# A GpSimd fill behind each gather: one word, or six rows of the slot gathered next

**Profile.** How to read it: one execution, slowest core, us unless ns; L and a number is a source line. 1 busy time by engine, 2 the same in 40 slices (tenths; PEclk the granted TensorE clock), 3 DMA queues, 4 the chain that set the end, 5 groups by cost and what they waited for, 6 DMA issues and landing times.

```text
span 16370.3 us, 99111 instructions
## 1 busy us (share of the span) xinstructions
PE 5288.3 (32%) x25608; PEld 2602.0 (16%) x25608; DVE 6380.6 (39%) x22280; ACT 2414.5 (15%) x3237; POOL 9813.4 (60%) x16484
## 2 busy tenths in 40 slices
PE   7883032650146103372023600448113350010000
PEld 3342010320123001131011300113002120000000
DVE  4654531454423443164432444225442245205400
ACT  3431011230013001131001300124000120000000
POOL 0003878118873687704887288750688728888887
PEclk8886565775557556586555755668555675555555
DMA  2110020100020002010002001201001200000000
GB/s 34 25 28 8 12 37 12 28 8 16 17 33 7 11 13 39 11 26 11 16 18 32 6 12 19 33 15 21 12 16 22 27 6 12 17 15 12 16 13 13
DMA packets 439186, 296.87 MB, mean 18 GB/s; under 512 B 190700, under 2 KB 400044, under 8 KB 438380
## 3 DMA queue, kind: packets, MB, share of 16 engines
q1 hardware_dynamic: 175032, 154.61, 5.8%
q0 software_dynamic: 262144, 134.74, 5.6%
q10 hardware_dynamic: 1440, 1.18, 0.0%
HBM read 204.96 MB, written 6.72 MB: 13 GB/s over the span
## 4 chain that ended last, share of the span: by engine, by line
DVE 21%; PE 21%; issue 21%; another core or an unknown queue 17%; POOL 15%; ACT 2%; DMA 1%; SPq 0%; ACTq 0%; DVEq 0%; PEldq 0%; POOLq 0%; PEld 0%
POOL got L179 11%; PE ps L1393 4%; PE ps L1376 3%; PE ps L1341 3%; DVE a_part L1495 3%; POOL nudge L187 2%; DVE p_topi L1645 1%; DVE ps L1658 1%; DVE p_topi L1649 1%; DVE p_rest L1642 1%; DVE ps L1660 1%; DVE p_first L1662 1%; PE ps L590 1%; PE ps L477 1%
## 5 line engine op out<-in xcount | busy, mean ns | idle before, releaser
L179 POOL DMA_INDIRECT got<-in_L_ffn_expert_v,expert x8192 | 7848.9, 958 | 6004.3 <-DVE expert L1701 4256.4
L1495 DVE TENSOR_REDUCE a_part<-ps 128x1 f32<-128x512 f32 (+3 forms) x2304 | 1380.2, 640 | 1765.3 <-remote 1141.6
L1442 ACT ACTIVATE a_ex<-ps 128x1024 f32<-128x1024 f32 (+2 forms) x1408 | 1322.8, 965 | 2876.5 <-remote 1783.1
L1341 PE MATMUL ps<-a_ka,a_qa 96*128 96x512 bf16 (+11 forms) x3584 | 1092.1, 388 | 1541.6 <-DVE a_part L1495 623.0
L187 POOL MEMSET nudge<- 128x1 f32 x7612 | 888.6, 117 | 498.7 <-remote 388.0
L1763 PE MATMUL ps<-ident,merged 128*128 128x128 f32 x128 | 34.7, 389 | 3419.0 <-DMA p_lnb<-in_L_ffn_ln_b 1978.5
L1376 PE MATMUL ps<-a_qa,a_ka 99*128 99x512 bf16 (+12 forms) x3584 | 935.1, 358 | 351.4 <-issue 172.6
L1601 PE MATMUL ps<-p_keys,p_hT 32*128 32x256 f32 x1024 | 123.5, 623 | 2648.8 <-ACT p_score L1621 1470.0
L1393 PE MATMUL ps<-a_ex,a_va 128*32 128x512 f32 (+3 forms) x5632 | 804.6, 647 | 73.3 <-ACT a_ex L1442 61.6
L1341 PEld LDWEIGHTS ps<-a_ka,a_qa 96*128 96x128 bf16 (+3 forms) x3584 | 342.6, 106 | 2219.7 <-DVE a_part L1495 959.2
L1630 ACT ACTIVATE wt<-wt 128x128 f32<-128x128 f32 x64 | 19.8, 309 | 4548.3 <-DVE wt L1688 3831.4
(11 more groups left out here) (319 smaller groups left out, 10158.9 us busy)
## 6 DMA issues: line engine op xcount, KB each, us to landing
got<-in_L_ffn_expert_v,expert POOLq DMA_INDIRECT x8192
a_qa<-a_parts SPq DMA_DIRECT2D x288, 128.0 KB
a_ka<-a_parts SPq DMA_DIRECT2D x288, 128.0 KB
e_w<-in_L_ffn_W SPq DMA_DIRECT2D x64, 128.0 KB
e_w<-in_L_ffn_W SPq DMA_DIRECT2D x8, 1024.0 KB
p_wi<-in_L_ffn_W_inT SPq DMA_DIRECT2D x12, 256.0 KB
p_wo<-in_L_ffn_W_outT SPq DMA_DIRECT2D x12, 256.0 KB
x<-in_L_attn_x SPq DMA_DIRECT2D x2, 1024.0 KB
```

Source lines behind the costliest of these rows:

```text
L179: pool.indirect_dma_start(self.got[slot][:, j, :], None, self.a["L3_ffn_expert_v"], bass.IndirectOffsetOnAxis(self.expert[:, i, col:col + ...
L1341: last = pe.matmul(bank[:, c0:c1], qa[0:rows, h, qt * P:(qt + 1) * P], ka[0:rows, h, ch * HALF + c0:ch * HALF + c1], start=True, stop=True)
L1442: act.activation(ex[:, 2 * (n // 2 % 2) + pair, :, 0:width], ps[:, 2 * (n % 2):2 * (n % 2) + 2, 0:width], ACT.Exp, scale=0.25).then_inc(s[ ...
L1495: dve.tensor_reduce(dst, bank, AX.X, ALU.max).then_inc(s["freed"], 1)
```

**Timings so far.**

| | before |
|---|---|
| median of the timed runs | 13126.23 us |
| span of the profiled execution | 16370.3 us |
| busy GpSimd (POOL) | 9813.4 us, 60% |
| busy VectorE (DVE) | 6380.6 us, 39% |
| busy TensorE (PE) | 5288.3 us, 32% |
| busy ScalarE (ACT) | 2414.5 us, 15% |
| granted TensorE clock, mean | 0.614 |

**Task.**

```python
def _L3_ffn_ref(x, W_in, keys_a, keys_b, u_shared, expert_v, W_out, ln_w, ln_b):
    D, H, K, S = (256, 8, 16, 128)
    ...
    top_scores, top_pos = jax.lax.top_k(prod_s_flat, K)
    top_expert_idx = jnp.take_along_axis(prod_i_flat, top_pos, axis=-1)
    top_weights = jax.nn.softmax(top_scores, axis=-1)
    sel_v = expert_v[top_expert_idx]
    activation = jax.nn.sigmoid(jnp.einsum('bthd,d->bth', h, u_shared))[..., None]
    weighted_v = jnp.einsum('bthk,bthkd->bthd', top_weights, sel_v)
    expert_out = activation * weighted_v
    ...
```

**Modification.** Behind gather `j` of a slot, the fill writes zeros to rows `j + 3` to `j + 8` of the same slot, 6 rows or 192 words in each partition, which are gathered later; near the end of the slot fewer rows are left, and behind the last three gathers the one word is filled as before. The waits and the number of fills stay as they are.

```diff
@@ -67,6 +67,7 @@
 RING = 10
 STEPS = (6, 18, 30, 42, 52)
 LANES = 3
+PAUSE = 6
 FLYING = 3
 assert 2 * (FLYING - 1) <= STEPS[0]
 
@@ -184,7 +185,8 @@
             else:
                 if self.nudges:
                     pool.wait_ge(s["nudged"], self.nudges)
-                pool.memset(self.nudge[:, :], 0.0).then_inc(s["nudged"], 1)
+                ahead = self.got[slot][:, j + 3:min(j + 3 + PAUSE, RG), :] if j + 3 < RG else self.nudge[:, :]
+                pool.memset(ahead, 0.0).then_inc(s["nudged"], 1)
                 self.nudges += 1
```

**Effect.** New time over old: 1.0811, so slower.

The kernel became slower: 14191.28 us median (14181.65 to 14208.02) against 13124.7 us for the kernel before (the median with a fourth run), a ratio of 1.0811 with a 95% interval of 1.0798 to 1.0824. That is 1067 us, or 148 ns for each of the 7228 fills that became longer.

The account below looks back on a forecast made before the run. The prediction took GpSimd's stream to bound only the program's end, about 1900 fills, with idle room in the middle. 13126 us plus 120 in the tail plus 20 for the middle gave 13266 us, 8 in 10 between 13020 and 13400.

Parts of the forecast that it names:

- In the middle the stream has room, so added work is mostly swallowed: Mid-program on GpSimd: 4256.4 us idle in 7 waits for new indices swallows most added work, leaving 20 us.
- The longer fill costs 118 ns more: Fills behind GpSimd gathers: 235 ns for 192 words against 117 ns for one, at 0.61 ns a word.
- Part hides in the gap ahead of the next gather: GpSimd, between fill and next gather: the gap swallows part, leaving 60 to 70 ns a fill, 120 us in the tail.
- Spacing the gathers out may serve them better: Descriptor writing or other engines: 20 ns less for each of 8192 gathers, ending about 12970 us; chance of faster 0.27.

**Why the prediction was wrong.**

The forecast was 13266 us, slower by 140 us; the kernel took 14191 us, 1067 us slower. The direction was right and the size far outside the range.

**Main cause of the outcome.** The change makes 6588 of the 7612 fills on GpSimd 276 ns long in place of 117, and with it the spacing of two gathers, from start to start, 1.39 us in place of 1.25. GpSimd's stream of gathers, fills and sums sets the kernel's end from its first gather to its last, so the added time is paid for every long fill. By the median spacings in the traces (1.392 us after the change, 1.249 us in a kernel whose fill is one word, written into the slot) it is 0.143 us, 942 us for the 6588 fills, and the 640 fills of 32 to 160 words add some 40 us by their own medians. The other 85 us of the 1067 are not assigned. Some of it may lie in gathers that take far longer than usual: those over 1.1 us are 331 with 566 us together after the change, 195 with 325 us in the kernel with the one word in the slot. Why was not tested. A kernel with the long fills on the last quarter of the gathers alone cost 246 us, one with them on the first three quarters alone 797 us, which add up to 1043 us. A one-word fill written to the same place cost nothing (ratio 1.0001), and 96 words 435 us.

**"In the middle the stream has room, so added work is mostly swallowed": this step failed, and it is the larger part of the error.** I counted about 1900 fills at the end of the program and 20 us for all the others. The long fills on the first three quarters of the gathers cost 797 us by themselves, those on the last quarter 246 us, where I had 120. The room was read from 4256.4 us of waits for indices in a profiled execution of 16370.3 us, though the timed runs took 13126 us; and one of its seven waits, of 1432.5 us, stood ahead of the first gather and not in the middle. A kernel that differs only in where its one word is written was profiled at 13129.5 us and shows 1439.1 us of such waits, all ahead of the first gather. The trace of before held the warning. These are pieces of its chain, the first step of the sums of successive slots (start us, us):

```profile
15709.81 3.66 POOL got L207
...
15790.48 3.65 POOL got L207
15894.48 3.65 POOL got L207
...
15984.09 3.66 POOL got L207
16075.80 3.65 POOL got L207
16164.14 3.64 POOL got L207
...
16255.78 3.66 POOL got L207
```

Six slots took 545.97 us, 91.0 us each. The kernel has 128 slots (8 layers of 8 tiles, two slots a tile), and the first gather began at 1442 us: 128 times 91.0 is 11648, and 1442 more is 13090 us, within 0.3% of the timed 13126 us. The stream alone, without a pause, already fills the timed program. I had noted that the timed program has less idle time than the trace, and still priced the middle at 20 us; the sum says that it had none.

**"The longer fill costs 118 ns more": too small.** I took 195 ns for 128 words from a fill among the constants at the start, and 117 ns for one word from the fills among the gathers. These do not belong together: at the start one word took 89 ns, and among the gathers 128 words took 221. Either pair gives 0.82 to 0.83 ns a word, where the mixed one gave 0.61; 0.83 ns for 191 words on top of 117 ns would have given 276 ns, which is what was measured, 159 ns more. A kernel whose fills wrote 96 words says the same, with 197 ns a fill, 0.82 ns a word from 1 to 96 and from 96 to 192. The Trainium skill, GPSIMD Engine Reference, section 3.1, gives 1.03 cycles an element for loop bodies with few operations, and reckons with 1.2 GHz; an estimate from that page, with a fill taken for such a body, is 0.86 ns a word, and the traces agree within 5%.

**"Part hides in the gap ahead of the next gather": the mechanism is there, the size was wrong.** I took 60 to 70 ns as visible, between 25 ns, from one fill of 0.21 us after which the gather came no later, and 100 ns, from the 0.16 us that stood behind a long sum. The second reading was the right one. Taking the fill away altogether saved only 25 us and left the gathers 1.25 us apart, so the gap swallows a fill of one word whole; but 0.16 us must follow the fill's end inside 0.30 us, which leaves room for about 0.14 us of fill, an estimate from these two gaps. The shorter fills of the changed kernel bear it out: the median spacing was 1.26 us with 32 words (143 ns), 1.28 with 64 (169 ns) and 1.31 with 96 (195 ns). Of the 159 ns that were added some 20 were swallowed and 140 showed. The single row of 0.21 us was an exception and should not have had a say against the rule: only 46 of the 7612 fills in that trace have a gather less than 0.14 us behind their recorded end, and for 12 of these the gather even begins ahead of it, so such records say little. So the forecast was 65 ns on 1900 fills, and the chip paid 140 ns on 6588, and less on 640 more.

**"Spacing the gathers out may serve them better": did not happen.** Waits for landed gathers were 186.2 us after the change and 196.0 us with the one-word fill, and the gathers took 986 ns on average against 964, longer and not shorter.

The Trainium skill, Perfetto Trace Analysis, section GPSIMD Engine Instruction, advises to time a GpSimd instruction by the start-to-start spacing of consecutive ones and not by its reported duration. This case agrees: fills of 117 ns added 25 us in all to the kernel and not the 890 us that their durations add up to, while the spacings (1.25, 1.25, 1.31 and 1.39 us with 0, 1, 96 and 192 words) order and size all four times.

**What to carry to other kernels.**

Before reading slack from a trace whose span is far from the timed runs, multiply the period of the suspected stream by its count and add its start: if that gives the timed figure, the stream has no slack, whatever idle time the trace shows. Price an instruction put between two others by what it does to their start-to-start spacing: up to what the gap ahead of the next one can take in (here some 0.14 of 0.30 us) it is free, beyond that it is paid in full, times its count. Take the two durations that give a price per word from the same surroundings: the set-up fills here were 26 to 28 ns shorter than those among the gathers at either length, and one of each kind made the price a quarter too low.

**What the runs showed of the hardware.**

Indirect gathers that follow each other directly on GpSimd are not issued back to back: each is 0.94 us long and the next starts 0.30 us after its end, 1.25 us apart, though only 0.16 us stand between a 2.37 us sum and the gather behind it. The gap hides a one-word fill almost wholly (25 us for 7612 of them). What fills the 0.30 us was not settled. Nor was why the profiled execution of the kernel before was 25% longer than its timed runs, while those of the six kernels profiled after it lay within 0.1% of their own times.
